# Summing the sizes of two feed-forward weights on VectorE instead of ScalarE

## The chip, the cores and the metric

The kernel runs on all eight cores of one Trainium2 chip. Each core computes one sequence of the batch and does not talk to the others; the weights are the same for all. The time is the device time of the slowest core, in microseconds.

## The reference, cut to what matters

One transformer layer on x of shape (8, 512, 256) in fp32: an attention whose weights come from differences of displacements inside a window of 64 tokens, a layer norm, a feed-forward layer with ternary weights, and a second layer norm.

```python
disp = (x @ W_disp.T)                                  # 16 heads of 16
strain = disp_win - disp[:, :, :, None, :]             # 64 earlier tokens less the token
fused = strain @ strain_fused_w.T + strain_fused_b     # 32 features
logits = (gelu(bond + pos) @ bond_out_w.T) - 10 * sigmoid(gelu(damage) @ damage_out_w.T + damage_out_b)
weights = softmax(where(cmask, logits, -inf))
x = layernorm(x + einsum(weights, val_win) @ c_proj_w.T)
def ternary(w):
    scale = maximum(mean(abs(w)), 1e-8)
    return clip(round(w / scale), -1, 1)
x = layernorm(x + gelu(x @ ternary(W1).T + b1) @ ternary(W2).T + b2)
```

The change touches mean(abs(w)) of W1 (1024 x 256) and of W2 (256 x 1024).

## The kernel before, in words

Tokens run in four blocks of 128 (b = 0 to 3). A block has 16 units; a unit handles four of the 64 window offsets for all 16 heads, as one 128 x 2048 tile of the seven-slot buffer `ring` (fewer columns in block 0, where the window begins outside the sequence). For each unit VectorE subtracts for 9 heads (`strain`, L629) and GpSimd for 7 (L573), ScalarE takes the gelu (L442), TensorE multiplies by the output weights into `lg_ps` (L896). Four units make a round; a round's logits are copied out (`logits_out`, L621), turned (L910), go through tanh on ScalarE (L451) and are combined on VectorE (L670). A block's 16 units end in a maximum (L679), a subtraction (L694), exponentials (L457), a skewed write to HBM and a read back (L386, L393), and then value products, projection, norms and the feed-forward layer of that block, mixed into the units of the next.

Each engine has its own written-out program: a loop over `step`, four steps to a unit, in which tables of numbers (`ABS_AT`, `FEAT_OUT_AT`, `TERN_AT` and others) say at which step an operation stands. Within one step the order of the `for` lines decides. Strains are issued five units ahead of the gelu (`LEAD`). So an engine waits in order: what stands behind a waiting instruction waits too.

Block 0 computes its displacements in pieces. TensorE multiplies x by W_disp (`displacement`, L842, four times), VectorE copies the result to `shift` (`displacements`, L768), TensorE multiplies that by the fused weight (`features`, L854), VectorE copies the result to `feat_sb` (`features_out`, L614, four times; the tile `band` lends the space). After the second L614 copy SyncE writes the features of the first 256 tokens to HBM (L405) and reads them back shifted into `past` (L410) and `now` (L412). Strains of block 1 wait for these reads.

The sizes of the feed-forward weights are needed for the thresholds of `ternary` (L650, L652, four calls on VectorE). `weight_size(n, part)` sums one half of one weight, 1024 columns on each of 128 partitions, into one column of `tern`; four calls cover w1 and w2. It runs on ScalarE at the steps of `ABS_AT`. `ternary_sum` on TensorE (L917) waits for all four (`tern_sum`) and adds the partitions up; `ternary_total` on VectorE (L635 to L640) waits for that and makes the thresholds. The first turn of logits on TensorE waits for `ternary_total`, as both use the bank `lt_ps`.

Of the kernel before, what the change touches and what calls it, by code (L numbers as in the profile page):

```python
# [5 lines left out]
ACT = mybir.ActivationFunctionType  # L6
AX_X = mybir.AxisListType.X
# [74 lines left out]
FEAT_PARTS = ((1, 2), (2, 4))  # L82
VALUES_AT = (36, 52, 68, 92)
VALUES_OUT_AT = (44, 64, 72, 112)
ABS_AT = (8, 12, 16, 16)
TOTAL_AT = (20,)
TOTAL_OUT_AT = (20,)
TERN_AT = (44, 80, 92, 108)
# [11 lines left out]
def chunk_on_act(k):  # L100

    return k % 2 == 1
# [13 lines left out]
def post_ln_block(nc, xT, x_rows, dispT, strain_pack, diag_pack, small_pack, bias_rows, val_proj, w1T, w2T, out):  # L116
# [3 lines left out]
    with ExitStack() as ctx:  # L120
# [25 lines left out]
        hT = sb("hT", P, FC, P)  # L146
# [21 lines left out]
        tern = sb("tern", P, 10)  # L168
# [4 lines left out]
        ppw = small[0:BD, GRP * 32 + 2:GRP * 32 + 2 + FEAT]  # L173
        rel = small[0:BD, GRP * 32 + 2 + FEAT:GRP * 32 + 2 + FEAT + W]
        feat_sb = band[:].rearrange("p a s h -> p (a s h)").rearrange("p (g n) -> p g n", g=HPG)
        wtmp = hT[:].rearrange("p f t -> p (f t)")

        wd = pt_sb[:, 0, :, :].rearrange("p h t -> p (h t)").rearrange("p (c n) -> p c n", c=CC)
        wv, cp = vp[:, 0, :, :], vp[:, 1, :, :]
# [46 lines left out]
        def wait(eng, s, n):  # L226

            if n > 0:
                eng.wait_ge(s, n)
# [9 lines left out]
        def listed(step, at):  # L239

            return [n for n in range(len(at)) if step == at[n]]
# [105 lines left out]
        def weight_half(n, part):  # L347

            v = (w1[:].rearrange("p a b -> p (a b)"), w2[:].rearrange("p a b -> p (a b)"))[n]
            return v[:, part * FC * P:(part + 1) * FC * P]  # L350
# [83 lines left out]
        @block.scalar  # L434
        def _(act):
            def gelu(g):
                b, lo = g // UNITS, first_token(g // UNITS, unit_offset(g))
                v = ring[:, g % SLOTS, :, lo:P]
                u = unit_offset(g) // UW
                act.wait_ge(diff_dve, g + 1)  # L440
                act.wait_ge(diff_pool, g + 1)
                nc.scalar.activation(v, v, ACT.Gelu, bias=posb[:, u:u + 1]).then_inc(gelu_done, 1)  # L442

            def chunk_out(k):
                act.wait_ge(*chunk_made(k))
                nc.scalar.copy(chunk_home(k), chunk_bank(k)).then_inc(chunk_act, 1)

            def damage_tanh(r):
                act.wait_ge(lt_full, r + 1)
                wait(act, logit_done, r - 1)  # L450
                nc.scalar.activation(th[:, r % 2, :, :], logits_of(1), ACT.Tanh, bias=half_bias[:], scale=0.5).then_inc(tanh_done, 1)  # L451

            def exponentials(b):
                for parts in head_parts(b):
                    act.wait_ge(sub_done, 2 * b + parts.stop)
                    e = E_[:, b % 2, parts, :].rearrange("p a n -> p (a n)")
                    nc.scalar.activation(e, e, ACT.Exp).then_inc(exp_done, parts.stop - parts.start)  # L457
                    if b == TB - 1:
                        act.wait_ge(exp_done, 2 * b + parts.stop)
                        act.dma_start(*skewed(b, parts.start, 1)).then_inc(skew_out[b % 2][parts.start], 16)  # L460

            def hidden_gelu(b, n):
                act.wait_ge(h_full, 2 * b + n + 1)

                wait(act, f2_full, b)
                nc.scalar.activation(hT[:, 4 * n:4 * n + 4, :].rearrange("p f t -> p (f t)"), hidden_bank(b, n),  # L466
                                     ACT.Gelu).then_inc(h_gelu, 1)

            def late_turn(n):

                if n == 0:
                    act.wait_ge(ot_full, TB + 1)
                    act.wait_ge(cp_full, TB - 1)
                else:
                    act.wait_ge(xt_full, TB + 1)
                    act.wait_ge(h_full, 2 * (TB - 1))
                nc.scalar.copy((oT_sb, x1T)[n][:, 1, :], turned_bank(TB - 1, 1)).then_inc(late_evac, 1)  # L477

            def weight_size(n, part):
                act.wait_ge(w_in[n], 16)  # L480
                wait(act, tern_sum, 2 * n + part)
                nc.scalar.activation(wtmp, weight_half(n, part), ACT.Abs,
                                     accum_out=tern[:, 2 * n + part:2 * n + part + 1]).then_inc(tern_sum, 1)


            act.dma_start(wd, dispT.rearrange("(c p) n -> p c n", p=P)).then_inc(disp_in, 16)
            act.wait_ge(zeros_done, 1)
            nc.scalar.activation(half_bias[:], past[:, 0, 0:1], ACT.Gelu).then_inc(half_bias_made, 1)
            for k in range(CHUNKS):
                if chunk_on_act(k):  # L490
                    chunk_out(k)
            act.wait_ge(small_in, 16)
            act.wait_ge(half_bias_made, 1)
            nc.scalar.mul(half_bias[:], dbias, 0.5).then_inc(half_bias_made, 1)
            act.wait_ge(half_bias_made, 2)
            act.wait_ge(pos_made, 1)
            for step in range(STEPS):
                if step in units:
                    gelu(step // BEAT)
                for n in listed(step, ABS_AT):  # L500
                    weight_size(n // 2, n % 2)
                for r in rounds_due(step, TANH_AT):
                    damage_tanh(r)
                for b in due(step, EXP_AT):
                    exponentials(b)
                for n in listed(step, LATE_TURN_AT):
                    late_turn(n)
                for n in range(2):
                    for b in due(step, GELU_AT[n]):
                        hidden_gelu(b, n)  # L510
# [90 lines left out]
        def _(dve):  # L601
# [21 lines left out]
            def strain(g):  # L623
                b = g // UNITS
                features_ready(dve, b)
                wait(dve, slot_used, g - SLOTS + 1)
                dve.wait_ge(now_full, b + 1)
                to, before, at = strain_operands(g, 0, DVE_HEADS, now_ps[:, 0:DVE_HEADS, :])
                nc.vector.tensor_tensor(to, before, at, ALU.subtract).then_inc(diff_dve, 1)  # L629

            def ternary_total():
                dve.wait_ge(tern_tot, 1)
# [22 lines left out]
            def values_out(n):  # L655
                dve.wait_ge(v_full, n + 1)
                nc.vector.tensor_copy(V1[:, 2 * n:2 * n + 2, :, 0:HS].rearrange("p k h d -> p (k h) d"),
                                      sum_ps[:].rearrange("p (k d) -> p k d", d=HS)).then_inc(v_evac, 1)
# [126 lines left out]
            for step in range(STEPS):  # L785
                for r in rounds_due(step, OUT_AT):
                    logits_out(r)
                for b in listed(step, FEAT_OUT_AT):
                    features_out(b)
                for b in listed(step, DISP_OUT_AT):  # L790
                    displacements(b + 1)
                for n in listed(step, VALUES_OUT_AT):
                    values_out(n)
                for _ in listed(step, TOTAL_OUT_AT):
                    ternary_total()
                for n in listed(step, TERN_AT):
                    ternary(n // 2, n % 2)
                for r in rounds_due(step, COMBINE_AT):
                    combine(r)
                for b in due(step, MAX_AT):  # L800
                    if b == TB - 1:
                        last_maximum()
                    else:
                        maximum(b)
                    for parts in head_parts(b):
                        less_maximum(b, parts)
                for _ in listed(step, EARLY_MAX_AT):
                    early_maximum()
                for n in range(HG):
                    for b in due(step, COPY_AT[n]):  # L810
                        band_turned(b, n)
                for _ in listed(step, EARLY_ATTN_AT):
                    early_attention()
                for b in due(step, ATTN_AT):
                    attention_out(b)
                for b in due(step, ATTN_OUT_AT):
                    attention_turned(b)
                for b in due(step, STATS_AT):
                    sum_and_stats(2 * b)
                for b in due(step, NORM_AT):  # L820
                    normalise(2 * b)
                for b in due(step, TOKENS_OUT_AT):
                    tokens_turned(b)
                for b in due(step, FEED_STATS_AT):
                    sum_and_stats(2 * b + 1)
                for b in due(step, RESULT_AT):
                    normalise(2 * b + 1)
                if step in units and step // BEAT + LEAD < ALL:
                    strain(step // BEAT + LEAD)
# [348 lines left out]
```

## Time and profile before

| | |
|---|---|
| time, median of 3 runs | 202.24 us (202.0 to 202.7) |
| the profiled execution | 201.89 us; its span on the slowest core, core 4, is 200.1 us, so 1.8 us lie around the span |
| spans of the eight cores | 197.8 to 200.1 us |
| busy on core 4 | TensorE 172.9 us, VectorE 154.4, ScalarE 149.1, GpSimd 137.9 |
| the four weight sums on ScalarE | passes of 1.04 us and accumulator reads of 0.19 us, from 16.3 to 23.4 us |
| granted TensorE clock | 0.931 to 0.946 in the mean of the span |

All starts below are microseconds from the beginning of the span of the core named. A row gives the start, the duration, the engine, the line of the kernel, the operation, the tile written and the tile read, the shapes and the number of instructions merged into the row. In square brackets stands how long the engine had been idle, and what released it. The chain of waits is followed back from the last instruction.

### The profile page before, as it was taken

The numbers are of one execution on the slowest core, as the hardware profiler recorded it, in microseconds if no ns is written. First come the engines' busy times: TensorE is split into PE (matmuls) and PEld (weight loads), VectorE is DVE, ScalarE is ACT, GpSimd is POOL, SyncE is SP. The second block draws the span as 40 slices with busy tenths as digits, with TensorE's granted clock in tenths as the row PEclk, the third lists the DMA queues.
The fourth block names the chain that finished last, engine by engine and source line by source line (L and its number), as shares of the span: only waits on it lengthen the run. The fifth ranks groups of instructions, "written<-read, shape, count | busy, mean of one in ns | idle before, by whom it ended". The sixth has DMA issues, their size and how long they took to land.

```text
span 200.1 us, 3921 instructions; the slowest of 8 cores (197.8 to 200.1 us)
## 1 busy us (share of the span) xinstructions
PE 172.9 (86%) x1450; PEld 103.5 (52%) x1450; DVE 154.4 (77%) x215; ACT 149.1 (74%) x117; POOL 137.9 (69%) x97
## 2 busy tenths in 40 slices
PE   7829999869919919999889999997899999989991
PEld 7505654433411413444247545432683789878990
DVE  3399689899999999999999899889955595045302
ACT  2169999959899999999999999999899145200020
POOL 4779999389999999999999799949961000000101
PEclk9985699997975996999999999999999999999999
DMA  4997039839999181000000740000183003600000
GB/s 114 182 313 236 11 75 186 197 89 189 197 242 302 47 231 51 3 0 5 0 0 3 184 130 29 0 2 5 39 174 132 0 0 89 210 20 29 0 0 26
DMA packets 14787, 18.74 MB, mean 94 GB/s; under 512 B 1424, under 2 KB 11952, under 8 KB 14768
## 3 DMA queue, kind: packets, MB, share of 16 engines
q1 hardware_dynamic: 14336, 17.97, 36.4%
q10 hardware_dynamic: 432, 0.52, 0.9%
q8 instruction: 11, 0.18, 0.4%
q14 instruction: 8, 0.07, 0.1%
HBM read 12.98 MB, written 5.51 MB: 92 GB/s over the span
## 4 chain that ended last, share of the span: by engine, by line
PE 40%; DVE 29%; issue 14%; DMA 8%; SPq 4%; DVEq 1%; ACT 1%; POOL 1%; POOLq 0%; ACTq 0%
DVE ring L629 14%; PE lg_ps L896 14%; PE turn_ps L943 4%; PE sum_ps L1058 4%; DVE now_ps L679 3%; PE sum_ps L960 3%; DMA band<-band_scratch 3%; SPq L410 3%; DMA now<-features 2%; PE sum_ps L842 2%; PE now_ps L862 2%; PE lt_ps L1072 2%; DVE E_ L670 2%; DVE lg_sb L621 2%; PE turn_ps L854 1%
## 5 line engine op out<-in xcount | busy, mean ns | idle before, releaser
L573 POOL TENSOR_TENSOR ring<-past,now 128x896 f32<-128x896 f32 (+7 forms) x64 | 125.4, 1997 | 6.4 <-DMA now<-features 3.7
L442 ACT ACTIVATE ring<-ring,posb 128x2048 f32<-128x2048 f32 (+7 forms) x64 | 117.3, 1894 | 2.4 <-POOL ring L573 2.2
L629 DVE TENSOR_TENSOR ring<-past,now_ps 128x1152 f32<-128x1152 f32 (+7 forms) x64 | 79.8, 1277 | 2.6 <-PE now_ps L862 0.8
L896 PE MATMUL lg_ps<-ring,small 128*32 128x512 f32 (+14 forms) x512 | 67.3, 631 | 2.8 <-ACT ring L442 2.8
L583 POOL TENSOR_TENSOR rstd<-ve,minus_half 128x1 f32<-128x1 f32 x8 | 4.4, 551 | 49.2 <-DVE ve L752 49.2
L896 PEld LDWEIGHTS lg_ps<-ring,small 128*32 128x32 f32 x512 | 12.8, 115 | 25.2 <-issue 17.4
L910 PE MATMUL lt_ps<-ident,lg_sb 128*128 128x128 f32 x64 | 11.0, 297 | 7.2 <-DVE E_ L670 7.1
L910 PEld LDWEIGHTS lt_ps<-ident,lg_sb 128*128 128x128 f32 x64 | 7.3, 150 | 17.4 <-issue 16.8
L1058 PE MATMUL sum_ps<-w,hT 128*128 128x256 f32 x64 | 14.9, 381 | 0.0
L451 ACT ACTIVATE th<-lt_ps,half_bias 128x256 f32<-128x256 f32 x16 | 7.4, 464 | 9.9 <-PE lt_ps L910 9.8
L748 DVE BATCH_NORM_STATS2 stats<-sum_ps 128x6 f32<-128x256 f32 x8 | 3.4, 431 | 12.6 <-PE sum_ps L1058 11.3
L1058 PEld LDWEIGHTS sum_ps<-w,hT 128*128 128x128 f32 x64 | 11.9, 190 | 2.3 <-ACT hT L466 0.8
L699 DVE COPY pt_sb<-turn_ps 128x512 f32<-128x512 f32 x12 | 8.3, 689 | 4.1 <-PE turn_ps L943 4.0
L621 DVE COPY lg_sb<-lg_ps 128x512 f32<-128x512 f32 x16 | 11.0, 686 | 0.5 <-PE lg_ps L896 0.5
L1067 PE MATMUL lg_ps<-ident,ones 128*128 128x128 f32 x80 | 10.2, 276 | 0.0
L862 PE MATMUL now_ps<-shift,group_w 32*128 32x256 f32 x48 | 5.1, 435 | 5.7 <-DVE ring L629 5.7
L1067 PEld LDWEIGHTS lg_ps<-ident,ones 128*128 128x128 f32 x80 | 9.7, 192 | 0.3
L960 PEld LDWEIGHTS sum_ps<-V,pt_sb 128*64 128x64 f32 x192 | 6.4, 137 | 6.4 <-DVE pt_sb L699 4.2
L943 PEld LDWEIGHTS turn_ps<-ident,band 128*128 128x128 f32 x48 | 6.3, 194 | 6.4 <-issue 5.4
L699 DVE COPY pt_sb<-now_ps 128x512 f32<-128x512 f32 x4 | 2.7, 689 | 8.8 <-PE now_ps L943 8.5
L943 PE MATMUL turn_ps<-ident,band 128*128 128x128 f32 x48 | 8.4, 298 | 0.3
L477 ACT COPY oT_sb<-now_ps 128x128 f32<-128x128 f32 x1 | 0.3, 266 | 10.4 <-PE now_ps L971 10.4
(131 smaller groups left out, 222.5 us busy)
## 6 DMA issues: line engine op xcount, KB each, us to landing
band<-band_scratch SPq DMA_DIRECT2D x8, 512.0 KB, 5.3
past<-features SPq DMA_DIRECT2D x4, 512.0 KB, 10.6
band_scratch<-E_ SPq DMA_DIRECT2D x4, 512.0 KB, 13.0
band_scratch<-E_ SPq DMA_DIRECT2D x14, 128.0 KB, 2.4
w<-w1T SPq DMA_DIRECT2D x1, 1024.0 KB, 7.3
w<-w2T SPq DMA_DIRECT2D x1, 1024.0 KB, 12.1
past<-features SPq DMA_DIRECT2D x4, 256.0 KB, 6.5
now<-features SPq DMA_DIRECT2D x4, 224.0 KB, 10.9
```

What stands on the lines that cost most here:

```text
L442: nc.scalar.activation(v, v, ACT.Gelu, bias=posb[:, u:u + 1]).then_inc(gelu_done, 1)
L573: nc.gpsimd.tensor_tensor(to, before, at, ALU.subtract).then_inc(diff_pool, 1)
L621: nc.vector.tensor_copy(lg_sb[:, r % 2, :], lg_ps[r % 2][:]).then_inc(lg_evac, 1)
L629: nc.vector.tensor_tensor(to, before, at, ALU.subtract).then_inc(diff_dve, 1)
L699: nc.vector.tensor_copy(pt_sb[:, n % 2, :, :].rearrange("p h t -> p (h t)"), band_bank(b, n)).then_inc(pt_evac, 1)
L862: return nc.tensor.matmul(paired(bank)[:, r, :, :], group_w[rows, r, :, :].rearrange("p o f -> p (o f)"), shift[rows, :, UW - 1 + b * P:UW ...
L896: ins = nc.tensor.matmul(lg_ps[r % 2][32 * hg:32 * hg + 32, :].rearrange("p (h t) -> p h t", h=HPG)[:, :, lo:P], wlog[:, s, :], ring[:, g ...
L910: ins = nc.tensor.transpose(to[:, h // 2, h % 2, :, :, :], lg_sb[:, r % 2, h * P:(h + 1) * P], ident[:])
L943: ins = nc.tensor.transpose(band_bank(b, n)[:, h * P:(h + 1) * P], band[:, n // 2, :, n % 2 * HPG + h], ident[:])
L960: ins = nc.tensor.matmul(weigh_bank(b, n)[W * half:W * (half + 1), VW * head:VW * (head + 1)], pt_sb[:, n % 2, h, W * half:W * (half + 1)] ...
L1058: ins = nc.tensor.matmul(y, hT[:, f, :], w2[:, f, :], start=False, stop=(f == FC - 1))
L1067: nc.tensor.matmul(lg_ps[0][:, 0:P], ones[:], ident[:], start=True, stop=True)
```

## The change

`weight_size` moves from ScalarE's program to VectorE's. An activation with Abs and an accumulator, which also wrote its 1024 columns to a scratch part of `hT`, becomes one `tensor_reduce` with add and the absolute value taken on reading, which writes one column. The wait of each call for the one ahead (they shared the scratch) goes. `ABS_AT` moves the fourth call from step 16 to step 20. In VectorE's loop the call stands behind `displacements` and ahead of `ternary_total`.

```diff
-ABS_AT = (8, 12, 16, 16)
+ABS_AT = (8, 12, 16, 20)
...
-        wtmp = hT[:].rearrange("p f t -> p (f t)")
...
-            def weight_size(n, part):
-                act.wait_ge(w_in[n], 16)
-                wait(act, tern_sum, 2 * n + part)
-                nc.scalar.activation(wtmp, weight_half(n, part), ACT.Abs,
-                                     accum_out=tern[:, 2 * n + part:2 * n + part + 1]).then_inc(tern_sum, 1)
...
-                for n in listed(step, ABS_AT):
-                    weight_size(n // 2, n % 2)
...
+            def weight_size(n, part):
+                dve.wait_ge(w_in[n], 16)
+                nc.vector.tensor_reduce(tern[:, 2 * n + part:2 * n + part + 1], weight_half(n, part), AX_X, ALU.add,
+                                        apply_absolute_value=True).then_inc(tern_sum, 1)
...
+                for n in listed(step, ABS_AT):
+                    weight_size(n // 2, n % 2)
```

Line numbers of the changed kernel differ from those of before by some units; in the rows of the order below, each kernel has its own. VectorE before, from the strain of unit 7 to the first small step of `ternary_total`:

```order
L629 TENSOR_TENSOR ring<-past,now_ps 128x9x84
L629 TENSOR_TENSOR ring<-past,now_ps 128x9x112
L768 COPY shift<-sum_ps 128x2x128
L629 TENSOR_TENSOR ring<-past,now_ps 128x9x108
L621 COPY lg_sb<-lg_ps 128x512
L614 COPY band<-turn_ps 128x4x128
L768 COPY shift<-sum_ps 128x2x128
L635 TENSOR_REDUCE lt_ps<-lt_ps 128x2
```

and the same stretch of VectorE in the changed kernel:

```order
L624 TENSOR_REDUCE tern<-w 128x1
L620 TENSOR_TENSOR ring<-past,now_ps 128x9x84
L624 TENSOR_REDUCE tern<-w 128x1
L620 TENSOR_TENSOR ring<-past,now_ps 128x9x112
L764 COPY shift<-sum_ps 128x2x128
L624 TENSOR_REDUCE tern<-w 128x1
L620 TENSOR_TENSOR ring<-past,now_ps 128x9x108
L612 COPY lg_sb<-lg_ps 128x512
L605 COPY band<-turn_ps 128x4x128
L764 COPY shift<-sum_ps 128x2x128
L624 TENSOR_REDUCE tern<-w 128x1
L631 TENSOR_REDUCE lt_ps<-lt_ps 128x2
```

Two of the four sums now stand ahead of the first L768 copy (L764 in the changed kernel), three ahead of the second L614 copy (L605), and the fourth directly ahead of the total.

ScalarE before, from the gelu of unit 0 to that of unit 5:

```order
L442 ACTIVATE ring<-ring,posb 128x16x80
L442 ACTIVATE ring<-ring,posb 128x16x76
L442 ACTIVATE ring<-ring,posb 128x16x72
L482 ACTIVATE hT,tern<-w 128x1024
L442 ACTIVATE ring<-ring,posb 128x16x68
L482 ACTIVATE hT,tern<-w 128x1024
L442 ACTIVATE ring<-ring,posb 128x16x96
L482 ACTIVATE hT,tern<-w 128x1024 x2
L442 ACTIVATE ring<-ring,posb 128x16x92
```

and in the changed kernel:

```order
L441 ACTIVATE ring<-ring,posb 128x16x80
L441 ACTIVATE ring<-ring,posb 128x16x76
L441 ACTIVATE ring<-ring,posb 128x16x72
L441 ACTIVATE ring<-ring,posb 128x16x68
L441 ACTIVATE ring<-ring,posb 128x16x96
L441 ACTIVATE ring<-ring,posb 128x16x92
```

The gelus now follow one another without the sums between them. TensorE, GpSimd and SyncE keep their instructions in the same order.

## Rows read from the trace of the kernel before

**Rows 1.** Chain of waits, core 4: start, us, what held it.

```profile
35.22 4.86 DMA now<-features
```

**Rows 2.** Timeline of VectorE, core 4, 18 to 41 us.

```profile
18.16 0.93 DVE L629 TENSOR_TENSOR ring<-past,now_ps 128x756 f32<-128x756 f32 x1
...
20.70 0.43 DVE L768 COPY shift<-sum_ps 128x256 f32<-128x256 f32 x1 [0.49 <-PE sum_ps L842]
21.04 1.16 DVE L629 TENSOR_TENSOR ring<-past,now_ps 128x972 f32<-128x972 f32 x1
22.11 0.69 DVE L621 COPY lg_sb<-lg_ps 128x512 f32<-128x512 f32 x1
23.77 0.69 DVE L614 COPY band<-turn_ps 128x512 f32<-128x512 f32 x1 [0.97 <-PE turn_ps L854]
...
25.80 0.17 DVE L635 TENSOR_REDUCE lt_ps<-lt_ps 128x2 f32<-128x4 f32 x1 [0.67 <-PE lt_ps L917]
...
26.46 1.13 DVE L629 TENSOR_TENSOR ring<-past,now_ps 128x936 f32<-128x936 f32 x1
...
40.16 2.62 DVE L629 TENSOR_TENSOR ring<-past,now_ps 128x1152 f32<-128x1152 f32 x2 [0.77 <-DMA now<-features]
```

**Rows 3.** Busy us by stretch, core 4: PE, PEld, DVE, ACT, POOL, PEclk, DMA, GB/s.

```profile
13.60:23.80 10.20, 9.76 (x50) 5.34 (x51) 8.73 (x13) 10.00 (x14) 10.20 (x9) 0.51 0.53 160
26.46:39.39 12.93, 12.06 (x100) 5.66 (x98) 12.69 (x15) 12.93 (x9) 10.34 (x6) 1.00 0.75 159
```

**Rows 4.** Timeline of TensorE, core 4, 18 to 26 us.

```profile
18.58 2.08 PE L842 MATMUL sum_ps<-xp,pt_sb 128*128 128x128 f32 x8
...
21.66 2.08 PE L854 MATMUL turn_ps<-shift,diag_w 128*128 128x256 f32 x4
23.52 1.14 PE L842 MATMUL sum_ps<-xp,pt_sb 128*128 128x128 f32 x8
...
25.37 0.39 PE L917 MATMUL lt_ps<-tern,ones 128*128 128x4 f32 x2
```

**Rows 5.** Timeline of ScalarE, core 4, 16 to 44 us.

```profile
16.34 1.04 ACT L482 ACTIVATE hT<-w 128x1024 f32<-128x1024 f32 x1
...
36.00 5.46 ACT L442 ACTIVATE ring<-ring,posb 128x1984 f32<-128x1984 f32 x3
43.92 0.47 ACT L451 ACTIVATE th<-lt_ps,half_bias 128x256 f32<-128x256 f32 x1 [2.47 <-PE lt_ps L910]
```

**Rows 6.** VectorE's groups by form, core 4: busy us, mean ns, idle before.

```profile
L679 DVE TENSOR_REDUCE now_ps<-E_ 128x16 f32<-128x1024 f32 x3 | 6.3, 2088 | 0.1
...
L694 DVE TENSOR_TENSOR E_<-E_,now_ps 128x1024 f32<-128x1024 f32 x3 | 3.7, 1222 | 0.3
L748 DVE BATCH_NORM_STATS2 stats<-sum_ps 128x6 f32<-128x256 f32 x8 | 3.4, 431 | 12.6 <-PE sum_ps L1058 11.3 <-PE sum_ps L996 1.2
...
L629 DVE TENSOR_TENSOR ring<-past,now_ps 128x1008 f32<-128x1008 f32 x1 | 1.2, 1196 | 0.0
...
L605 DVE MEMSET E_<- 128x1024 f32 x1 | 0.9, 912 | 0.2 <-issue 0.2
```

**Rows 7.** First block-1 strain on core 6; maxima on cores 4, 6, 2.

```profile
38.96 2.62 DVE L629 TENSOR_TENSOR ring<-past,now_ps 128x1152 f32<-128x1152 f32 x2 [0.46 <-DMA now<-features]
L679 DVE TENSOR_REDUCE now_ps<-E_ x3: 2078/2089/2097, 61.5 to 137.1; 128x16 f32<-128x1024 f32 x3
L679 DVE TENSOR_REDUCE now_ps<-E_ x3: 2081/2095/2110, 60.3 to 136.0; 128x16 f32<-128x1024 f32 x3
L679 DVE TENSOR_REDUCE now_ps<-E_ x3: 2082/2091/2099, 59.2 to 136.6; 128x16 f32<-128x1024 f32 x3
```

**Rows 8.** Timeline of VectorE, core 7.

```profile
18.10 2.04 DVE L629 TENSOR_TENSOR ring<-past,now_ps 128x756 f32<-128x756 f32 x2
...
23.08 0.69 DVE L614 COPY band<-turn_ps 128x512 f32<-128x512 f32 x1 [0.34 <-PE turn_ps L854]
```

**Rows 9.** Span and mean granted clock of core 7.

```profile
core 7: 199.8 us, clock 0.932
```

## The prediction, made before the changed kernel was run

> **What bounds the kernel now.** I read four views, in this order: the chain of waits for the first 80 us, the timelines of VectorE, ScalarE and TensorE around 13 to 45 us (where the changed lines run), the DVE groups by form for prices, and the same places on other cores.
>
> The chain of waits says what the first 40 us hang on. It runs over TensorE into the copy of the displacement features out of PSUM (L614), from there through SyncE into the write of the features to HBM and the read back, whose last part lands at 35.22 + 4.86 = 40.08 us [rows 1]. Only then can the strains of token block 1 start: VectorE had been idle for 0.77 us at 40.16, released by that DMA [rows 2]. So the end of block 0 is set by the moment at which the second L614 copy starts, 23.77 us; from there to the landing lie 16.3 us of queue and transfer that no engine can shorten.
>
> What sets 23.77? VectorE had waited 0.97 us for TensorE there [rows 2]: TensorE was at a granted clock of 0.51 from 13.6 to 23.8 us, the 1.2 GHz level [rows 3], so displacement(1) and features(1) took 2.08 us each [rows 4]. The same eight matmuls of displacement took 1.14 us just behind, when the clock was back [rows 4]. VectorE is not late at this point: it also waited 0.49 us before the L768 copy at 20.70 [rows 2]. Its two waits ahead of the copy, 0.49 + 0.97 = 1.46 us, are all the slack that it has there.
>
> ScalarE, from which the work is taken, is not in this chain. It is busy without a gap to speak of (10.00 of 10.20 us and 12.93 of 12.93 in two stretches [rows 3]) until its last gelu of block 0 is through at 36.00 + 5.46 = 41.46 us, but then it waits 2.47 us for the turned logits at 43.92 [rows 5]. Those wait for the lt_ps bank, which VectorE's first combine clears, and the combine stands behind the strains that wait for the DMA. Whatever ScalarE gains before 41 us is lost in that wait.
>
> **The change, part by part.**
>
> *Removed from ScalarE.* Four passes of 1.04 us [rows 5], 4.2 us, and their short accumulator reads. Gelus of units 3 to 9 come earlier by up to that. Nobody waits for them: TensorE is busy for 9.76 of the 10.2 us up to the end of features(1) [rows 3], VectorE and GpSimd run their strains from their own queues, and unit 10's gelu needs a strain that VectorE now gives later. Gain on the path: none. The scratch writes to hT go too; nobody waited for them.
>
> *Added to VectorE: the price of one pass.* The trace of before has no sum over 1024 contiguous elements on VectorE. Rows near it [rows 6]: the subtraction L694, also 1024 contiguous fp32 elements read from SBUF, takes 1.222 us; BATCH_NORM_STATS2, which reduces 256 elements, takes 0.431, about what an elementwise operation of that size takes, so a reduction as such need not cost more per element. The floor is the memset of 1024 elements, 0.912 us; the ceiling is the maximum L679, a TENSOR_REDUCE of 1024 elements, 2.089 us. L679 reads along the offset axis, where neighbours lie 16 elements apart; the new reduction reads contiguous words like L694. I take L694's 1.22 us and keep 0.91 and 2.09 for the range. An instruction of VectorE starts some 0.08 us before the duration of the one ahead has run out (21.04 + 1.16 = 22.20, the next at 22.11 [rows 2]), so a pass moves what follows by 1.14 us.
>
> The Trainium skill, VectorE: DVE Perf Modes, "Rules for kernel authors", speaks against the change: it calls tensor_reduce the slowest operation of this engine, at one element a cycle at best, and advises restructuring where it is on the hot path. Its section on the TRN2 errata fits one-element-a-cycle fp32 operations by (N + 151)/0.96 ns; an estimate by that page is 1.22 us for 1024, and L694's 1.222 us agrees, while L679's 2.089 does not. The Trainium skill, SBUF — State Buffer, "Door 1: The DMA port swizzle", has a reason for L679: fp32 reads more than four elements apart leave a 16-byte line each time and pay for it. By those pages the sum below stands; by L679's price taken at face value it is the first rival.
>
> *Two passes ahead of the L768 copy, three ahead of the L614 copy.* From the order of the changed kernel and the durations of [rows 2, 6], core 4:
> 18.16 first pass; 19.30 strain (0.93 - 0.08 = 0.85); 20.15 second pass; 21.29 strain of 1008 elements (1.196 - 0.08 = 1.11); 22.40 the L768 copy, which stood at 20.70: 1.70 later. Then 22.74 third pass; 23.88 strain (1.16 - 0.09 = 1.07); 24.95 the L621 copy (0.61); 25.56 the L614 copy, which stood at 23.77: **1.79 later**. In short, 3 x 1.14 = 3.4 us less the 1.46 us of waits that they fill, and less twice 0.08, since an instruction behind a wait overlaps nothing. TensorE's features(1), queued behind the L768 copy, starts at 22.83 and is through by 24.9 even at 1.2 GHz [rows 4], before VectorE asks for it. So the copy now hangs on VectorE alone, and SyncE's transfers, which wait for it, land 1.79 later, at 41.87.
>
> *The fourth pass and the total.* 26.16 L768 copy; 26.50 fourth pass; it ends at 27.72. TensorE's ternary sum, which waits for all four, stood at 25.37 and now waits until 27.8, with displacement(3), the turn of the first logits and units 5 and on queued behind it. VectorE in turn waits for that matmul (0.43 us from its start to 25.80) and needs 0.67 us more for the small steps up to the strain that stood at 26.46: now 28.9, **2.4 later** [rows 2, 4]. From there to the end of its block-0 work at 40.16 - 0.77 = 39.39 VectorE was busy for 12.69 of 12.93 us [rows 3], so it can make up 0.2 us at most, and I take half; it is through at 39.39 + 2.4 - 0.1 = 41.7, just ahead of the DMA's 41.87. GpSimd and ScalarE wait for the same two. Block 1 starts 1.8 us late on core 4.
>
> *Behind that.* VectorE's queue from the first strain of block 1 on holds nothing that could be done ahead, and blocks 1 to 3 follow from one another, so the delay goes on to the end. Other cores show it: core 6 starts block 1 at 38.96, 1.20 us ahead of core 4, and its maxima start at 60.3 and 136.0 against 61.5 and 137.1, still 1.2 and 1.1 us ahead [rows 7].
>
> *Slowest of eight.* After the change the L614 copy hangs on VectorE's own queue on each core: 7.40 us behind the first of the strains (25.56 - 18.16). On core 7, whose strains stand at 18.10, it was at 23.08 [rows 8], with a shorter wait for TensorE; it will be at 25.50, 2.42 later. Its span of 199.8 becomes 202.2, core 4's 200.1 becomes 201.9; core 7's is in [rows 9], core 4's in the table above. The slowest core is then 202.2 in place of 200.1: **+2.1 us**. The profiled execution took 201.89 and the three runs 202.24 in the median; I put the difference on the latter: 204.3.
>
> **The rivals.**
>
> *The sum runs at L679's price.* 2.09 us, 0.87 more a pass. The L614 copy comes 1.79 + 3 x 0.87 = 4.4 late, VectorE's own work 2.4 + 4 x 0.87 - 0.1 = 5.8 late less the 0.77 that it had waited: 5.0. Then VectorE decides, and the time is about 202.24 + 5.2 = 207.4. For it: the only large TENSOR_REDUCE in the trace. Against it: its stride.
>
> *TensorE stays at 1.2 GHz longer.* Its new gaps (21.7 to 22.8, and before the ternary sum) lie where its clock came back. Then displacement(2) takes 2.08 instead of 1.14 us, VectorE's queue is 0.9 later, 42.6 instead of 41.7, and decides: +0.7 on core 4, some 205.0.
>
> *The delay is lost on the way.* On core 2 the first maximum starts 2.3 us ahead of core 4's (59.2 against 61.5), the third only 0.5 (136.6 against 137.1) [rows 7]. So a shift can be lost between 62 and 137 us. If the same share of 2.1 us were left, 0.5, the time is 202.7. Against it: cores 4 and 6 keep theirs.
>
> *ScalarE's stream was what held the kernel.* It has no gap up to 41.46 us, 1.3 us past the start of block 1. If its last gelu of block 0, and not the DMA, set the start of block 1, the 4.2 us come off: 198.0. It would decide if the DMA landed before that gelu's unit was done and VectorE's wait at 40.16 had another cause. Against it: that wait, and ScalarE's own 2.47 us at 43.92.
>
> **How the numbers follow.** Forecast +2.1 us: 0.72. Slow reduction: 0.10. TensorE longer at 1.2 GHz: 0.05. Delay lost: 0.08. ScalarE: 0.05. A measurement of this kernel tells 0.3%, 0.6 us, from no change; the first three cases are slower, the fourth is the same, the last faster. With the floor of 0.91 us a pass, 0.31 less three times, the shift is 2.1 - 0.9 = 1.2: 203.4. A little under it lies the delay that is half lost; above, the clock case at 205.0 and a pass of 1.5 us (3 x 0.28 more, 205.1). Range 202.9 to 205.6; outside lie the slow reduction, ScalarE's case and the delay lost in full, about 0.2.
>
> **What would show it.** Right: four TENSOR_REDUCE rows of about 1.2 us; on VectorE no wait before the L768 copy near 22.4 nor before the L614 copy near 25.5; the first strain of block 1 near 42 with a short wait for now<-features or none; ScalarE idle in 16 to 41 us; all maxima some 2 us later. Wrong: a pass of 2 us; the first strain of block 1 at 40 as before; a start at 42 but maxima of the last blocks at their old place; or ScalarE's gelus of block 1 earlier than before.

## The result and the profile after

The changed kernel takes 205.11 us (median of 4 runs, 204.66 to 205.99) against 202.22 us for the kernel before, measured beside it: a ratio of 1.0145 with a 95% interval of 1.0103 to 1.0187, 2.9 us slower. A second measurement gave 1.0121 (1.0084 to 1.0157), 2.5 us. The forecast was 204.3 us, +2.1. The profiled execution took 204.66 us with a span of 202.9, so 1.75 us lie outside it, about as many as before (201.89 less 200.1). Its page begins with the span and has the busy time of each engine, its share of the span and the instructions:

```profile
span 202.9 us, 3914 instructions; the slowest of 8 cores (200.3 to 202.9 us)
...
PE 173.7 (86%) x1450; PEld 103.7 (51%) x1450; DVE 158.7 (78%) x219; ACT 145.7 (72%) x109; POOL 137.9 (68%) x97
```

VectorE gained 4.3 us of busy time and ScalarE lost 3.4 against the slowest core of before (154.4 and 149.1 us on core 4). The slowest core is now core 5. Over the eight cores the mean span went from 199.2 to 201.5 us, +2.3; the slowest went up by 2.8.

The price of a pass, from VectorE's groups by form on core 4 (count, then busy us, mean ns of one, idle before):

```profile
L624 DVE TENSOR_REDUCE tern<-w 128x1 f32<-128x1024 f32 x4 | 4.8, 1208 | 0.0
```

It is 1.21 us, where L694's 1.222 stood for it [rows 6]; the maximum with 16 elements between neighbours still takes 2.09. The Trainium skill, VectorE: DVE Perf Modes, section on the TRN2 errata, gives (N + 151)/0.96 ns for an fp32 tensor_tensor add. An estimate by it is 1.22 us for 1024 elements; the row is a sum and not an add of two tensors, and it agrees.

VectorE's timeline on core 4, to be read against [rows 2]. L624 is the sum, L620 a strain, L764 the displacement copy (L768 before), L605 the features copy (L614 before), L631 the total's first step:

```profile
18.16 1.21 DVE L624 TENSOR_REDUCE tern<-w 128x1 f32<-128x1024 f32 x1
19.29 0.93 DVE L620 TENSOR_TENSOR ring<-past,now_ps 128x756 f32<-128x756 f32 x1
20.14 1.21 DVE L624 TENSOR_REDUCE tern<-w 128x1 f32<-128x1024 f32 x1
...
22.38 0.42 DVE L764 COPY shift<-sum_ps 128x256 f32<-128x256 f32 x1
22.71 1.21 DVE L624 TENSOR_REDUCE tern<-w 128x1 f32<-128x1024 f32 x1
...
25.52 0.68 DVE L605 COPY band<-turn_ps 128x512 f32<-128x512 f32 x1
...
26.44 1.21 DVE L624 TENSOR_REDUCE tern<-w 128x1 f32<-128x1024 f32 x1
28.13 0.17 DVE L631 TENSOR_REDUCE lt_ps<-lt_ps 128x2 f32<-128x4 f32 x1 [0.48 <-PE lt_ps L915]
28.80 1.13 DVE L620 TENSOR_TENSOR ring<-past,now_ps 128x936 f32<-128x936 f32 x1
...
41.65 2.61 DVE L620 TENSOR_TENSOR ring<-past,now_ps 128x1152 f32<-128x1152 f32 x2
```

Neither copy waits any more: the waits of 0.49 and 0.97 us are filled, and both copies stand where VectorE's own queue puts them, 1.68 and 1.75 us later than before. The strain behind the total starts 2.34 us later. The first strain of token block 1 starts at 41.65, 1.49 later, and has no wait for the features' DMA in its row, where it had 0.77 before, which took up part of the 2.34: on this core VectorE's queue, not the transfer, now sets the start of block 1. That holds on seven cores of eight; before, seven of eight waited for the DMA.

The eighth is core 5, which is also the slowest. Its timeline of VectorE:

```profile
25.12 0.68 DVE L605 COPY band<-turn_ps 128x512 f32<-128x512 f32 x1
...
42.77 1.35 DVE L620 TENSOR_TENSOR ring<-past,now_ps 128x1152 f32<-128x1152 f32 x1 [1.16 <-DMA now<-features]
```

and the piece of its chain of waits (start, us) that answers to [rows 1]:

```profile
36.44 6.25 DMA now<-features
```

Here the read back of the features ends last, and it took 6.25 us against 4.86.

ScalarE on core 5 shows what the work taken from it brought:

```profile
29.83 3.21 ACT L441 ACTIVATE ring<-ring,posb 128x1664 f32<-128x1664 f32 x2 [2.83 <-DVE ring L620]
...
46.92 0.47 ACT L450 ACTIVATE th<-lt_ps,half_bias 128x256 f32<-128x256 f32 x1 [5.95 <-PE lt_ps L908]
```

It waits 2.83 us for a strain in the middle of block 0 and 5.95 for the logits, 2.47 before on core 4 [rows 5]. The delay lasts: the three maxima of core 4 (shortest, median and longest in ns, then the starts of the first and the last, us) ran from 61.5 to 137.1 before [rows 7], and now run 1.5 and 2.2 us later:

```profile
L675 DVE TENSOR_REDUCE now_ps<-E_ x3: 2068/2089/2097, 63.0 to 139.3; 128x16 f32<-128x1024 f32 x3
```

The spans of the cores do not begin at the same work. So places on different cores are counted below from VectorE's second strain, which on core 4 before starts at 13.09 us:

```profile
13.09 5.07 DVE L629 TENSOR_TENSOR ring<-past,now_ps 128x684 f32<-128x684 f32 x6
```

Where the 2.77 us of span went, core 5 after against core 4 before, stretch by stretch: the second strain starts 0.39 earlier; the features copy is 1.74 later behind it; copy to first strain of block 1 takes 17.65 in place of 16.39, +1.26; block 1 takes the same; block 2 takes 35.27 in place of 34.14, +1.13 (of the cores of before, four have 34.1 and four 35.2 to 35.4); the rest is 0.97 shorter. So the delay of the copy, 1.74 of the forecast +2.1, is there, and two stretches that the forecast held fixed are longer on this core. But the slowest core is another one from run to run: in the four runs of the first measurement it is core 5, 2, 3 and 5. In the mean over the eight cores, block 1 starts 29.07 us behind the second strain in place of 26.50, +2.57, and block 2 takes 0.07 us longer.

**TensorE's clock** is the other thing that changed. Core 0 in two stretches (busy us of PE, PEld, DVE, ACT, POOL with counts; granted clock; DMA share; GB/s), before:

```profile
13.60:23.80 10.20, 10.20 (x64) 5.58 (x64) 8.96 (x13) 9.91 (x13) 10.20 (x8) 0.61 0.61 178
23.80:27.00 3.20, 3.20 (x28) 2.21 (x25) 2.47 (x7) 3.20 (x3) 3.20 (x3) 1.00 0.42 85
```

and after:

```profile
13.60:23.80 10.20, 8.78 (x47) 4.46 (x48) 10.20 (x14) 9.52 (x9) 10.20 (x8) 0.50 0.61 184
23.80:27.00 3.20, 3.20 (x15) 2.41 (x17) 2.73 (x5) 3.20 (x2) 3.20 (x2) 0.50 0.02 3
```

TensorE stood still for 1.4 of the 10.2 us, most of it waiting for VectorE's copy, and kept the 1.2 GHz level for 3.2 us more, with 15 matmuls where there were 28. In after, the first stretch at 1.2 GHz lasted 13.7 us on six cores and 6.8 on two (cores 4 and 6); before, 10.2 on seven and 6.8 on one. TensorE's timeline on core 5, one of the six:

```profile
22.46 2.08 PE L852 MATMUL turn_ps<-shift,diag_w 128*128 128x256 f32 x4 [1.12 <-DVE shift L764]
24.33 1.61 PE L840 MATMUL sum_ps<-xp,pt_sb 128*128 128x128 f32 x8
...
27.58 0.39 PE L915 MATMUL lt_ps<-tern,ones 128*128 128x4 f32 x2 [0.86 <-DVE tern L624]
```

The displacement matmuls at 24.33 take 1.61 us (1.91 on core 0) where they took 1.14 [rows 4]; VectorE's next copy waits 0.17 us for them (0.47 on core 0), and the strain behind the total stands 15.96 to 16.28 us behind the second strain on these six cores, 15.70 on cores 4 and 6.

### The profile page after: what moved, and what is told of

It reads as the page before. It is cut to its first block, busy times and chain, and to the rows that moved or that the text cites. A ratio compares the mean times of both kernels' runs of the same rounds, so it can differ in the third digit from the quotient of the medians.

```text
span 202.9 us, 3914 instructions; the slowest of 8 cores (200.3 to 202.9 us)
## 1 busy us (share of the span) xinstructions
PE 173.7 (86%) x1450; PEld 103.7 (51%) x1450; DVE 158.7 (78%) x219; ACT 145.7 (72%) x109; POOL 137.9 (68%) x97
## 3 DMA queue, kind: packets, MB, share of 16 engines
q1 hardware_dynamic: 14336, 17.97, 35.4%
## 4 chain that ended last, share of the span: by engine, by line
PE 36%; DVE 24%; issue 16%; DMA 10%; POOL 6%; SPq 4%; DVEq 1%; ACT 1%; POOLq 0%
PE lg_ps L894 14%; DVE ring L620 12%; POOL ring L564 5%; PE turn_ps L941 4%; PE sum_ps L1056 4%; PE sum_ps L958 3%; DMA now<-features 3%; DMA band<-band_scratch 2%; PE now_ps L860 2%; DMA pt_sb<-dispT 2%; DVE now_ps L675 2%; SPq L411 2%; PE lt_ps L908 2%; DMA band_scratch<-E_ 2%; DMA features<-band 1%
## 5 line engine op out<-in xcount | busy, mean ns | idle before, releaser
L620 DVE TENSOR_TENSOR ring<-past,now_ps 128x1152 f32<-128x1152 f32 (+7 forms) x64 | 79.8, 1275 | 2.6 <-DMA now<-features 1.2
L894 PEld LDWEIGHTS lg_ps<-ring,small 128*32 128x32 f32 x512 | 13.0, 116 | 26.5 <-issue 19.8
L908 PEld LDWEIGHTS lt_ps<-ident,lg_sb 128*128 128x128 f32 x64 | 7.3, 149 | 17.4 <-issue 16.8
L1065 PE MATMUL lg_ps<-ident,ones 128*128 128x128 f32 x80 | 10.2, 276 | 0.0
L926 PE MATMUL sum_ps<-vp,xp 128*128 128x256 f32 x32 | 8.0, 392 | 0.0
```

Source lines behind the costliest of these rows:

```text
L894: ins = nc.tensor.matmul(lg_ps[r % 2][32 * hg:32 * hg + 32, :].rearrange("p (h t) -> p h t", h=HPG)[:, :, lo:P], wlog[:, s, :], ring[:, g ...
L908: ins = nc.tensor.transpose(to[:, h // 2, h % 2, :, :, :], lg_sb[:, r % 2, h * P:(h + 1) * P], ident[:])
L1065: nc.tensor.matmul(lg_ps[0][:, 0:P], ones[:], ident[:], start=True, stop=True)
```

## The experiments

**Theory.** Two limits lie close together at the start of block 1: the transfer that the second features copy starts, and VectorE's own queue. The passes push both back, each by 1.14 us less what waits they fill; ScalarE gets nothing for the work it loses. **Rivals:** ScalarE's stream was worth something and hides a larger loss; only the passes ahead of the copy count; the loss is TensorE's clock and not the passes. Every ratio below is against the kernel before on the same chip; differences in us are the ratio's part of 202.7 us. A mean of spans over the cores is taken over the eight spans of each run that enters the ratio; for a difference of two kernels its standard error is 0.1 to 0.2 us. A mean of places is taken over the eight cores of one trace.

**Take the sums away from ScalarE and give them to nobody** (from the kernel before):

```diff
-                nc.scalar.activation(wtmp, weight_half(n, part), ACT.Abs,
-                                     accum_out=tern[:, 2 * n + part:2 * n + part + 1]).then_inc(tern_sum, 1)
...
+            for n in range(4):
+                nc.gpsimd.memset(tern[:, n:n + 1], (32.0, 16.0)[n // 2]).then_inc(tern_sum, 1)
...
```

> The kernel before without the four passes of ScalarE: the four columns of tern are filled with constants by GpSimd near the start, so the sizes of the weights are not computed. My theory (the start of block 1 hangs on the second L614 copy and the transfers behind it, ScalarE has slack): no gain, 202.2 us, within 0.6; first strain of block 1 on VectorE at 40 us with its wait for the DMA as before, ScalarE's wait ahead of the tanh near 44 us longer than 2.5 us. Rival (ScalarE's stream holds the kernel): up to 4.2 us off, 198.0.

Measured: ratio 1.0012 (0.9985 to 1.0039). ScalarE on core 4 waits for the logits for 4.52 us in place of 2.47; part of what it saved besides went into short waits for strains ahead of that:

```profile
43.30 0.47 ACT L450 ACTIVATE th<-lt_ps,half_bias 128x256 f32<-128x256 f32 x1 [4.52 <-PE lt_ps L904]
```

and VectorE's two copies keep their old places and their old waits:

```profile
20.67 0.43 DVE L762 COPY shift<-sum_ps 128x256 f32<-128x256 f32 x1 [0.49 <-PE sum_ps L836]
...
23.75 0.69 DVE L608 COPY band<-turn_ps 128x512 f32<-128x512 f32 x1 [0.97 <-PE turn_ps L848]
```

So ScalarE's stream held nothing up (by the interval, a gain of 0.3 us at most), and the whole 2.5 to 2.9 us of the change are the price of the work on VectorE.

**Only the first weight's two passes on VectorE** (steps 8 and 12; the other two stay on ScalarE, both at step 16):

```diff
+SUM_AT = (8, 12)
...
+                for n in listed(step, SUM_AT):
+                    vector_size(n // 2, n % 2)
...
```

Each of the two engines counts its passes on a semaphore of its own, and TensorE's ternary sum waits for both.

> Only the two passes over w1 stand on VectorE (ahead of the L768 copy), those over w2 stay on ScalarE. My theory (what counts is where a pass stands): the L768 copy comes 1.7 us later as in the changed kernel, features(1) follows it and is through near 24.9 on core 4, the second L614 copy 1.2 us later than before; VectorE's own work is through at 40.8. Time before plus 1.2 to 1.5: 203.6. Rival (VectorE's work adds up, each pass costs the same wherever it stands): half of the measured 2.9, plus 1.45, so this run alone does not tell; see w2_vector.

Measured: 1.0063 (1.0033 to 1.0093), +1.3 us, inside the forecast. VectorE on core 0: the features copy still waits a little, so the two passes cost less than twice 1.14.

```profile
24.74 0.69 DVE L616 COPY band<-turn_ps 128x512 f32<-128x512 f32 x1 [0.49 <-PE turn_ps L863]
26.45 0.43 DVE L775 COPY shift<-sum_ps 128x256 f32<-128x256 f32 x1 [1.02 <-PE sum_ps L851]
...
41.23 2.61 DVE L631 TENSOR_TENSOR ring<-past,now_ps 128x1152 f32<-128x1152 f32 x2
```

The wait of 1.02 us shows a second part that the forecast had not: on five cores, this one among them, the first stretch at 1.2 GHz lasted 13.7 us, and block 1 starts 28.1 to 28.5 us behind the second strain, set by VectorE's queue. On the three cores where that stretch was shorter it starts at 26.9 to 27.4, after a wait for the DMA, as on core 4:

```profile
39.23 2.62 DVE L631 TENSOR_TENSOR ring<-past,now_ps 128x1152 f32<-128x1152 f32 x2 [0.39 <-DMA now<-features]
```

So the 1.3 us are a mixture of two cases, and that they lie inside the forecast is in part luck.

**Only the second weight's two passes on VectorE** (steps 16 and 20; the first weight's stay on ScalarE at 8 and 12):

```diff
+SUM_AT = (-1, -1, 16, 20)
...
```

> Only the two passes over w2 stand on VectorE (the third and fourth place), those over w1 stay on ScalarE. My theory: the third pass fills the 0.97 us that VectorE waits for features(1), the copy comes 0.1 later; the fourth delays the thresholds by some 0.95, VectorE's own work is through at 40.3 against the DMA's 40.1. Time before plus 0.2 to 0.3: 202.5. Rival (each pass costs the same): plus 1.45, 203.7.

Measured: 1.0041 (1.0011 to 1.0071), +0.8 us: above the forecast and below the rival, a miss on the size; the interval, 0.2 to 1.4 us, touches the forecast and just leaves out the rival's 1.45. VectorE on core 0 (L635 is the pass, L616 the features copy):

```profile
20.47 1.22 DVE L635 TENSOR_REDUCE tern<-w 128x1 f32<-128x1024 f32 x1 [0.19 <-DMA w<-w2T]
...
23.28 0.68 DVE L616 COPY band<-turn_ps 128x512 f32<-128x512 f32 x1
```

The pass does fill the waits of VectorE, and the copy lies 10.75 to 11.34 us behind the second strain on the eight cores, 9.60 to 10.69 before: a little later, not the whole pass. What the forecast left out is the leg from copy to block 1, 17.2 us and more on four cores against 16.4 on core 4 before. On three of them it ends in a wait for the DMA, the longest on core 5; on the fourth, core 6, VectorE waits 1.72 us for TensorE within it:

```profile
41.45 2.62 DVE L631 TENSOR_TENSOR ring<-past,now_ps 128x1152 f32<-128x1152 f32 x2 [1.39 <-DMA now<-features]
```

The two halves, 1.3 and 0.8, add up to 2.1 of the 2.5 to 2.9 us, which the intervals allow. In the mean of spans over the cores they do not add up: 0.97 and 0.58 us above the kernel before, against 2.60 for all four passes (after_again). That fits the forecasts, 1.2 to 1.5 and 0.2 to 0.3 against 2.1: VectorE's waits can be filled only once.

**The same four passes, all at step 20, behind the features copy** (from the changed kernel):

```diff
-ABS_AT = (8, 12, 16, 20)
+ABS_AT = (20, 20, 20, 20)
```

> The changed kernel with all four passes at step 20, behind the second L614 copy and the next L768 copy, directly ahead of the total. The transfers are then not held up by any pass. My theory (VectorE's own queue is the other limit, 0.8 us behind the transfers): features copied at 23.8 on core 4 as before, the data land at 40.1, but VectorE reaches the strain that stood at 26.5 only at 30.8 and is through with block 0 at 43.6: first strain of block 1 near 43.6 without a wait for the DMA, time before plus 3.4: 205.6. Rival (only the transfer chain counts): 202.2, faster than the changed kernel by 2.9.

Measured: 1.0243 (1.0204 to 1.0282), +4.9 us. If only passes ahead of the copy counted, this kernel would be as fast as before. VectorE on core 0 (L605 the features copies, L624 the sums):

```profile
23.73 0.69 DVE L605 COPY band<-turn_ps 128x512 f32<-128x512 f32 x1 [0.91 <-PE turn_ps L852]
24.97 4.59 DVE L624 TENSOR_REDUCE tern<-w 128x1 f32<-128x1024 f32 x4
30.70 1.13 DVE L620 TENSOR_TENSOR ring<-past,now_ps 128x936 f32<-128x936 f32 x1
34.85 0.69 DVE L605 COPY band<-turn_ps 128x512 f32<-128x512 f32 x1 [1.69 <-PE turn_ps L852]
...
45.12 1.35 DVE L620 TENSOR_TENSOR ring<-past,now_ps 128x1152 f32<-128x1152 f32 x1
```

The copy at 23.73 has its wait back, so its transfer is in time, and still block 1 starts at 45.12, without a wait for the DMA. VectorE's queue alone is a limit of its own. More than the passes is lost: TensorE stands still in front of the ternary sum,

```profile
29.61 0.39 PE L915 MATMUL lt_ps<-tern,ones 128*128 128x4 f32 x2 [4.24 <-DVE tern L624]
```

and VectorE then waits 1.69 us for features that TensorE has queued behind it. From 30.3 to 33.7 us the granted clock of this core is 0.50. On core 3, the slowest, the granted clock from 30 to 35 us is 0.50 and that wait 2.81. The forecast lacked this second loss.

**The features copy earlier** (from the kernel before; no pass is moved):

```diff
-DISP_AT = (12, 16, 20)
-DISP_OUT_AT = (16, 20, 24)
-FEAT_AT = (8, 16, 24, 32)
-FEAT_OUT_AT = (8, 20, 28, 40)
+DISP_AT = (8, 16, 20)
+DISP_OUT_AT = (12, 20, 24)
+FEAT_AT = (8, 12, 24, 32)
+FEAT_OUT_AT = (8, 16, 28, 40)
```

> The kernel before with displacement(1), the L768 copy and features(1) one unit earlier on TensorE and VectorE and the second L614 copy ahead of unit 9's strain. The sums stay on ScalarE. My theory (two limits lie close together: the transfers behind the L614 copy, and VectorE's own queue 0.8 us ahead of them): the copy comes 1.2 us earlier, near 22.5 on core 4, the data land near 38.9, VectorE's own work is through at 39.4 to 39.5 as before and now decides: time before less 0.6, ratio 0.997; the wait for the DMA at the first block-1 strain is gone on most cores. Rival (the transfer chain alone): less 1.2.

Measured: 0.9971 (0.9950 to 0.9992), 0.6 us faster. VectorE on core 4:

```profile
22.80 0.69 DVE L614 COPY band<-turn_ps 128x512 f32<-128x512 f32 x1 [1.59 <-PE turn_ps L854]
...
39.55 2.61 DVE L629 TENSOR_TENSOR ring<-past,now_ps 128x1152 f32<-128x1152 f32 x2
```

The copy stands 0.97 us earlier and block 1 starts 0.61 earlier (1.17 and 0.81 counted from the second strain), and its wait for the DMA is gone, on six cores of eight. The gain stops where VectorE's queue takes over.

**The same, and one copy taken from VectorE's queue** (the first values copy goes to ScalarE; the edit against early_copy):

```diff
+                if step == VALUES_OUT_AT[0]:
+                    act.wait_ge(v_full, 1)
+                    nc.scalar.copy(V1[:, 0:2, :, 0:HS].rearrange("p k h d -> p (k h) d"),
+                                   sum_ps[:].rearrange("p (k d) -> p k d", d=HS)).then_inc(v_evac, 1)
...
-                    values_out(n)
+                    if n:
+                        values_out(n)
```

> early_copy, and the first copy of the values out of PSUM (0.69 us, ahead of the ternary steps) goes from VectorE to ScalarE, which had 2.5 us of slack at 43.9. Both limits move: transfers 1.2 us earlier, VectorE's own queue 0.6 earlier, ScalarE 0.6 later but still ahead of its tanh. Time before less 1.2, ratio 0.994. If VectorE's queue were not a limit, the same as early_copy.

Measured: 0.9946 (0.9919 to 0.9973), 1.1 us faster than before; it beats both kernels. On core 4 the two limits now meet:

```profile
38.37 2.62 DVE L633 TENSOR_TENSOR ring<-past,now_ps 128x1152 f32<-128x1152 f32 x2 [0.33 <-DMA now<-features]
```

Block 1 starts 0.93 us earlier than in [rows 2], counted from the second strain (1.79 from the beginning of the span, of which 0.86 lie ahead of that strain), and the DMA ends last again, by 0.33. ScalarE pays with its spare time (its wait for the logits on this core is 0.46 in place of 2.47 us):

```profile
42.13 0.47 ACT L451 ACTIVATE th<-lt_ps,half_bias 128x256 f32<-128x256 f32 x1 [0.46 <-PE lt_ps L915]
```

**Each of ScalarE's passes twice** (from the kernel before): is ScalarE's slack real?

```diff
+                nc.scalar.activation(wtmp, weight_half(n, part), ACT.Abs,
+                                     accum_out=tern[:, 2 * n + part:2 * n + part + 1]).then_inc(size_twice, 1)
+                act.wait_ge(size_twice, 2 * n + part + 1)
...
```

> The kernel before with each of ScalarE's four passes made twice, 4 x 1.13 = 4.5 us more on ScalarE. My theory (before, ScalarE's sums end at 23.4 us and are wanted by TensorE at 25.4, and its gelus have 2.5 us to spare at 43.9): the last sum ends at 27.9, the ternary total comes 2.6 us late and VectorE's queue with it, through at 41.9 against 40.2; ScalarE's last gelu of block 0 ends at 46.0, 2.1 us behind the tanh's old start. Time before plus 1.7 to 2.1: 204.2. Rival (ScalarE's stream holds the kernel, no slack): plus 4.5. Rival (ScalarE does not matter at all): same.

Measured: 1.0131 (1.0091 to 1.0171), +2.7 us, somewhat above the forecast. TensorE on core 1:

```profile
27.53 0.39 PE L920 MATMUL lt_ps<-tern,ones 128*128 128x4 f32 x2 [3.33 <-ACT hT L485]
...
31.22 1.53 PE L857 MATMUL turn_ps<-shift,diag_w 128*128 128x256 f32 x4
```

The loss does not come by way of ScalarE's gelus, since ScalarE still waits 1.22 us for the logits of block 1 on this core: TensorE waits for the sums, and the displacements and features queued behind them are late. So ScalarE's work could be taken away for nothing, but not doubled for nothing; its last pass already stood close ahead of the moment at which TensorE asks for it.

**The changed kernel once more**, for the size and for what differs between its executions:

> The changed kernel once more beside the others, for a closer ratio: it had 1.0145 with an interval of 1.0103 to 1.0187. My forecast's terms give 1.0104 (2.1 us); with TensorE's clock coming back later on about half of the cores, as the first profile shows, 2.1 to 2.9 us, 1.010 to 1.014.

Measured: 1.0121 (1.0084 to 1.0157). The slowest core is now core 7. Its clock had come back earlier, and its TensorE then stood still for the fourth pass:

```profile
27.28 0.38 PE L915 MATMUL lt_ps<-tern,ones 128*128 128x4 f32 x2 [2.05 <-DVE tern L624]
...
30.47 2.05 PE L852 MATMUL turn_ps<-shift,diag_w 128*128 128x256 f32 x4
```

The same core in two stretches, columns as for core 0 above:

```profile
23.80:27.00 3.20, 1.43 (x14) 0.61 (x13) 3.20 (x5) 2.83 (x2) 3.20 (x3) 1.00 0.10 19
27.00:31.00 4.00, 3.72 (x23) 2.30 (x24) 3.25 (x8) 2.12 (x2) 2.41 (x3) 0.74 0.28 57
```

After the wait the granted clock falls from 1.00, features(2) runs at 2.05 us, the 1.2 GHz price of [rows 4], and VectorE's copy of it waits 1.72 us. Core 4 of this execution shows the same wait and the same fall. Cores 4 and 6 of the first trace had the same wait too, and their granted clock stayed at 1.00; core 4 there:

```profile
27.71 0.39 PE L915 MATMUL lt_ps<-tern,ones 128*128 128x4 f32 x2 [2.05 <-DVE tern L624]
...
30.22 1.13 PE L852 MATMUL turn_ps<-shift,diag_w 128*128 128x256 f32 x4
```

So the wait alone does not decide. Block 1 starts 30.1 us behind the second strain on the two cores with the fall, 28.6 on the two without.

**TensorE kept at work with matmuls that nobody reads** (from the changed kernel), ahead of features(1) and of the ternary sum:

```diff
+                if step in (FEAT_AT[1], TOTAL_AT[0]):
+                    for _ in range(4):
+                        nc.tensor.matmul(lt_ps[:, P:2 * P], ones[:], ident[:], start=True, stop=True)
```

> The changed kernel with four dummy matmuls of TensorE (128 x 128, into a part of lt_ps that nobody reads then) ahead of features(1) and four ahead of the ternary sum, where TensorE waits for VectorE's passes. They fit into the waits at 1.2 GHz (0.9 of 1.1 us) and delay nothing there. Theory (the part of the loss above my 2.1 us comes from TensorE's clock, which comes back later because of these waits): the granted clock returns to full some 3 us sooner on most cores, the strain that follows the ternary total some 0.5 us sooner, time of the changed kernel less 0.4 to 0.8: ratio to before 1.009 to 1.011. Rival (the waits do not matter to the clock): ratio as for the changed kernel, 1.012 to 1.014, and the clock back as late as there.

Measured: 1.0119 (1.0075 to 1.0162), not to be told from the changed kernel's 1.0121. In the trace it did what it was meant to. TensorE on core 0 (L1091 are the added matmuls, L852 is features(1)):

```profile
21.00 1.33 PE L1091 MATMUL lt_ps<-ident,ones 128*128 128x128 f32 x8
22.16 1.03 PE L852 MATMUL turn_ps<-shift,diag_w 128*128 128x256 f32 x4
```

features(1) runs at full clock, the first stretch at 1.2 GHz is 10.2 us on five cores and 6.8 on three, and the strain behind the total stands 15.7 us behind the second strain on every core, where six cores of the changed kernel had 16.0 to 16.3. Block 1 starts at 28.69 us behind that strain in the mean over cores, against 29.07 and 29.33 in the two traces of the changed kernel. Block 2 took longer in this trace, 35.30 us in the mean over cores against 34.77 and 35.06; whether that belongs to the edit is open. That the lower clock in these places costs some 0.4 to 0.6 us at the start of block 1 is shown. In the total it is only indicated: the interval of the ratio is 0.9 us wide to either side, and in the mean of spans over the cores this kernel lies 2.15 us above the kernel before, the changed kernel 2.60 (after_again), 0.45 less with a standard error of 0.2. Either way most of the loss stays when the clock comes back early, so the rival that the clock is the loss falls.

## Why the prediction was right, and where its sizes were off

**What bounds the kernel: right.** The features copy sets the transfer (early_copy: 0.97 us earlier, 0.6 us gained), and ScalarE is in no chain (no_sums: nothing gained).

**The price of a pass: right.** 1.208 us for a forecast of 1.22. With it falls the rival of L679's price, 207.4 us; the Trainium skill, SBUF — State Buffer, "Door 1: The DMA port swizzle", names such a stride as a reason for slower reads, and the two rows, 1.21 contiguous and 2.09 strided, agree with it without showing the cause.

**Positions on core 4: right.** 22.38 for 22.40; 25.52 for 25.56; 28.80 for 28.9; 41.65 for 41.7. The copy is 12.42 us behind the second strain on all eight cores, 12.47 by the forecast: it hangs on VectorE's queue alone everywhere.

**Which of the two limits ends last: a tie, taken the wrong way.** "Just ahead of the DMA's 41.87" left 0.2 us between them, and the forecast took the DMA. VectorE's queue ended last on seven cores in the first trace and on all eight in the second. On core 4 this changes nothing: 41.65, and a span of 201.5 for the forecast's 201.9.

**TensorE at 1.2 GHz for longer: underrated.** It was a rival of its own, with a chance of 0.05 and 0.9 us on VectorE's queue. It happened on six cores, at 0.5 us, beside the forecast mechanism and not in place of it. VectorE's queue by the forecast puts block 1 at 41.7 - 13.09 = 28.6 us behind the second strain; with 0.5 more on six cores that is 29.0 in the mean, and 29.07 was measured (26.5 before, 27.07 on core 4, the slowest). That the queue lies there is shown by the trace. That the 0.5 us are part of the measured time is indicated and not shown: in the mean of spans over the cores the added matmuls took 0.45 us off, with a standard error of 0.2, and the ratio did not tell it.

**The slowest core: picked wrongly.** The forecast took lengths of single cores for lasting ones. It put the slowest core at core 7 with +2.1, from that core's span before; core 7 came out fastest of the eight, and the slowest was core 5 with +2.8. And it took the 16.3 us "that no engine can shorten" as fixed: they were 17.6 on core 5, with the read back alone at 6.25 us for 4.86, and put its block 1 at 30.07 us behind the second strain, the latest of the eight. The leg had varied before the change already, from 15.2 to 16.8 us over the eight cores, and reached 17.6 us in early_copy_v, where no sum is on VectorE. Why it varies, no run here settles. Nor does the slowest core explain by how much the time lies above the forecast, 0.8 us in the first measurement and 0.4 in the second: it lies 1.55 us above the mean of the eight in the runs of after_again and 1.55 in the kernel before beside it, and the mean itself grew by 2.60. As far as the runs show, the term that was too small is therefore VectorE's queue with the waits in it: block 1 at 28.6 us behind the second strain by the forecast, 29.07 and 29.33 in the two traces.

**The other rivals fell.** ScalarE's stream (198.0) by no_sums. The delay lost on the way (202.7) by the maxima of core 4, 1.5 us late in block 1 and 2.2 late in block 3, and by the mean over the cores: block 1 starts 2.57 us later, the span is 2.3 longer.

## What to carry to other kernels

Busy shares do not say where work is cheap: VectorE with 154.4 us and ScalarE with 149.1 were about equally loaded, and yet four passes cost 2.5 to 2.9 us on the one and their removal gave nothing on the other, because of what stands behind them in each queue. Where two limits end close together (0.77 us apart on core 4 before), moving the later one alone gains no more than the distance (0.6 us here), and both have to be followed on every core; the waits that new work fills are all that it gets for nothing. If an engine in program order is made to wait, price what is queued behind the wait too, at the lower clock.

## What the runs showed of the hardware

A wait of TensorE for another engine's result can cost more than its own length. In the changed kernel 2.05 us of waiting were followed by a fall of the granted clock from 1.00 to a mean of 0.74 over 4 us and features at 2.05 us on core 7 of one execution, and by no fall on cores 4 and 6 of another. In behind_copy waits of 4.24 us went with a fall on all eight cores, and features were late by 1.69 us on core 0. Where the clock was still at its lower level, a wait of 1.12 us went with a first 1.2 GHz stretch of 13.7 us in place of 10.2; with matmuls put into that wait (after_warm) the stretch was 10.2 or 6.8 us on all eight cores.

A sum over 1024 contiguous fp32 elements with the absolute value took 1.208 us on VectorE, no more than an elementwise operation of that size (1.222): the reduction as such cost nothing extra here.
